# A transformer block's last stage: the MLP of one unit laid between the attention pieces of the next

**Profiler page.** One profiled execution on the slowest core, in us unless ns is written; L12 is line 12 of the kernel. 1 busy time (PEld: TensorE's weight loads), 2 busy tenths in 40 slices (PEclk: granted clock), 3 DMA queues, 4 the chain that ended last, 5 costly groups with the idle time before them and its releaser, 6 DMA issues.

```text
span 897.0 us, 12225 instructions
## 1 busy us (share of the span) xinstructions
PE 775.6 (86%) x4190; PEld 438.0 (49%) x4190; DVE 612.6 (68%) x847; ACT 415.2 (46%) x747; POOL 148.6 (17%) x144
## 2 busy tenths in 40 slices
PE   5888888697999999999999999989859879879867
PEld 5655555474343333333333333244447467567556
DVE  6857867667988988898888888131366475565542
ACT  2232323251027877787777777655313413322331
POOL 6331121131540000000000040011013013022020
PEclk9899999897559999999999999778989999999969
DMA  8400000257651333242425150102110000000000
GB/s 227 150 1 0 1 1 1 94 186 206 150 119 48 89 79 96 69 108 57 108 57 116 49 119 14 64 1 74 49 49 1 1 24 1 1 23 1 1 24 24
DMA packets 25438, 55.72 MB, mean 62 GB/s; under 512 B 4114, under 2 KB 11460, under 8 KB 23860
## 3 DMA queue, kind: packets, MB, share of 16 engines
q1 hardware_dynamic: 22788, 47.62, 19.5%
q0 software_dynamic: 2608, 7.54, 2.9%
HBM read 27.42 MB, written 14.81 MB: 47 GB/s over the span
## 4 chain that ended last, share of the span: by engine, by line
PE 65%; DVE 14%; ACT 12%; DMA 3%; issue 3%; POOL 2%; SPq 1%; ACTq 0%; POOLq 0%; DVEq 0%
PE ps L627 16%; PE ps L863 15%; PE ps L877 15%; ACT probs L1608 7%; PE ps L673 5%; PE ps L990 5%; PE ps L843 3%; DVE negmax_g L1403 3%; DVE negmax L1114 2%; DMA x_tok<-in_x_dram 2%; PE ps L681 2%; DVE tmp L1143 1%; PE ps L675 1%; PE ps L684 1%; POOL xT L490 1%
## 5 line engine op out<-in xcount | busy, mean ns | idle before, releaser
L1403 DVE TENSOR_REDUCE negmax_g<-ps 128x1 f32<-128x1024 f32 x256 | 302.1, 1219 | 44.8 <-PE ps L843 43.1
L1608 ACT ACTIVATE probs<-ps 128x512 f32<-128x512 f32 x512 | 265.9, 606 | 139.9 <-PE ps L863 85.7
L863 PE MATMUL ps<-qs,ks 50*128 50x512 f32 x510 | 197.1, 467 | 22.9 <-ACT probs L1608 17.2
L843 PE MATMUL ps<-ka,qa 48*128 48x512 f32 x448 | 182.9, 480 | 0.8 <-DVE negmax_g L1403 0.8
L863 PEld LDWEIGHTS ps<-qs,ks 50*128 50x128 f32 x510 | 85.7, 191 | 186.6 <-ACT probs L1608 154.5
L877 PE MATMUL ps<-probs,v_grp 128*32 128x512 f32 x1024 | 142.3, 629 | 0.0
L843 PEld LDWEIGHTS ps<-ka,qa 48*128 48x128 f32 x448 | 76.7, 190 | 12.6 <-DVE negmax_g L1403 5.3
L1143 DVE RECIPROCAL tmp<-ps 128x512 f32<-128x512 f32 x16 | 53.6, 3353 | 38.9 <-PE ps L684 38.9
L490 POOL TENSOR_TENSOR xT<-xh,xT 128x512 fp32r<-128x512 f32 x32 | 40.2, 1279 | 237.6 <-ACT xh L1500 122.5
L673 PE MATMUL ps<-qT,kbd 128*128 128x512 f32 x192 | 61.9, 449 | 10.8 <-ACT maxT L1522 7.5
L1114 DVE TENSOR_REDUCE negmax<-ps 128x8 f32<-128x512 f32 x64 | 43.9, 690 | 28.8 <-PE ps L627 28.6
(11 more groups left out here) (173 smaller groups left out, 851.8 us busy)
## 6 DMA issues: line engine op xcount, KB each, us to landing
qs<-qa SPq DMA_DIRECT2D x14, 384.0 KB, 6.5
ks<-ka SPq DMA_DIRECT2D x14, 384.0 KB, 7.3
q_parts<-parts SPq DMA_DIRECT2D x8, 512.0 KB, 3.7
k_parts<-parts SPq DMA_DIRECT2D x8, 512.0 KB, 5.2
att_sums<-sums POOLq DMA_DIRECT2D x16, 256.0 KB, 2.7
qa<-q_parts SPq DMA_DIRECT2D x28, 128.0 KB, 3.1
ka<-k_parts SPq DMA_DIRECT2D x28, 128.0 KB, 2.7
x_tok<-in_x_dram SPq DMA_DIRECT2D x4, 512.0 KB, 12.1
```

Of the source, the lines that this page charges most:

```text
L843: mm = nc.tensor.matmul(ps[:, 4 + 2 * h + k, :], q_at[rows, slot, q * P:(q + 1) * P], k_at[rows, slot, k * CH:(k + 1) * CH], start=True, s ...
L863: nc.tensor.matmul(ps[:, score_bank(u), :], ks[b][rows, j // 2, kb * P:(kb + 1) * P], qs[b][rows, j // 2, ch * CH:(ch + 1) * CH], start=Tr ...
L1403: nc.vector.tensor_reduce(negmax_g[:, h * QT // 2 + at:h * QT // 2 + at + 1], ps[:, 4 + 2 * h:6 + 2 * h, :].rearrange("p a n -> p (a n)"), ...
L1608: nc.scalar.activation(probs[:, (s % 2) * HG + HEADS[i], :], ps[:, score_bank(u), :], ACT.Exp, scale=SCALE).then_inc(sa_exp_done, 1)
```

**Old kernel.**

| What | Value |
|---|---|
| median of 3 runs | 899.34 us (899.03 to 900.5) |
| profiled execution: its own time, its span | 898.63 us, 897.0 us |
| TensorE matmuls busy (PE) | 775.6 us, 86% |
| VectorE (DVE), ScalarE (ACT), GpSimd (POOL) busy | 612.6, 415.2, 148.6 us |
| chain that ended last, by engine | PE 65%, DVE 14%, ACT 12% |
| reciprocal of a normalisation (DVE), mean | 3353 ns |
| 128x512 exponential of the cross-attention (ACT), mean | 597 ns |
| 128x512 GELU (ACT), mean | 689 ns |

**Task.**

```python
def mha(q_in, k_in, v_in, ...):      # 16 heads of 16 features
    scores = einsum('bqhd,bkhd->bhqk', Q, K) / sqrt(DH)
    attn = softmax(scores, axis=-1)
    return einsum('bhqk,bkhd->bqhd', attn, V).reshape(Bq, Lq, D) @ ow + ob

x = L0_xcond(x, ctx, cond)                          # first cross-attention block
xn = ada_ln(x, t_emb, ln1_g, ln1_b, aff1_w, aff1_b)
x = x + mha(xn, xn, xn, ...)                        # self-attention, 1024 keys
x = x + mha(x, ctx, ctx, ...)                       # cross-attention, 64 keys
xn = ada_ln(x, t_emb, ln2_g, ln2_b, aff2_w, aff2_b)
h = gelu(xn @ ffn_w1 + ffn_b1)                      # 256 -> 1024, exact GELU
x = x + (h @ ffn_w2 + ffn_b2)                       # 1024 -> 256
```

**Change tried.** The MLP is cut into single hidden blocks (`hidden`, one of eight) and single output pieces (`mlp_out`, one of eight), and TensorE takes them between the pieces of the next unit's cross-attention: scores, shift, weights and weighted sums, and output projection. The last two output pieces of a unit go into the next iteration. `attend` is split into `weights` and the weighted sums, and unit 0's attention stands ahead of the loop. VectorE, ScalarE and GpSimd get the matching order; on VectorE the row norm is split into a beginning and an end. The scores of the last stage and of the first cross-attention rotate over four banks instead of two. The self output projection writes banks 0 and 1 instead of 2 and 3, and for all units but the first reads a buffer of its own (`selfT`). In the last of the eight halves of the self-attention the heads of a step come in the order 0, 1, 2, 3 instead of 0, 2, 1, 3; heads of even and odd number lie in different row halves.

```diff
@@ -61,6 +61,12 @@
 LEAD = 6
+def heads_of(half):
+
+    return (0, 1, 2, 3) if isinstance(half, int) and half == NG * NB - 1 else HEADS
+
...
         w_q0 = at("w_q0", 16384, [2, DB, D], F32R)
         w_p0 = at("w_p0", 17408, [2, DB, D], F32R)
+        selfT = at("selfT", 16384, [2, DB, CH], F32R)
         v_grp = at("v_grp", 16384, [NB, TB, HG, 2 * DH])
         attT = at("attT", 18432, [NB, DB, CH])
...
+        def self_out(c, b):
+
+            return outT[b] if (c, b) == UNITS[0] else selfT
+
         def token_rows(c, b, first=0, n=QB):
...
@@ -595,14 +606,15 @@
                     elif (c, b) == (0, 1):
                         bias_cross(0, 0)
             for i, (c, b) in enumerate(UNITS):
-                if i + 1 < len(UNITS):
-                    low_cross(*UNITS[i + 1])
+                after = UNITS[i + 1] if i + 1 < len(UNITS) else None
                 root(px, c, b)
+                if after:
+                    low_cross(*after)
                 low_rows(p4, "hT_high", "hT_low", c, b)
-                if i + 1 < len(UNITS):
-                    bias_cross(*UNITS[i + 1])
                 pool.wait_ge(px["normed"][b], c + NC + 1)
                 add_bias("L1_xcond_ffn_b2", c, b, p4["b2_added"])
+                if after:
+                    bias_cross(*after)
         @block.tensor
...
@@ -642,16 +654,16 @@
                     if i % 2:
                         last.then_inc(done[b], 1)
-            def scores(ph, c, b, blocks=range(QB)):
+            def scores(ph, c, b, blocks):
                 pe.wait_ge(ph["q_high"][b], (c + 1) * DB)
                 pe.wait_ge(ph["q_low"][b], (c + 1) * DB)
                 for i in blocks:
                     for d in range(DB):
                         u = i * DB + d
-                        if u >= 2:
-                            pe.wait_ge(ph["max_done"][b], c * QB * DB + u - 1)
-                        products(bank(b, u % 2), lambda l, _: qT[b][:, l, d, i * P:(i + 1) * P],
+                        if u >= 4:
+                            pe.wait_ge(ph["max_done"][b], c * QB * DB + u - 3)
+                        products(bank(b, u % 4), lambda l, _: qT[b][:, l, d, i * P:(i + 1) * P],
                                  lambda r, _: kbd[:, r, b, d, :], 1).then_inc(ph["s_full"][b], 1)
             def shift(ph, n, b):
...
@@ -662,11 +674,11 @@
                     last = nc.tensor.transpose(turned[:, i * P:(i + 1) * P], max_parts[:, b, i, :], ident_h[:])
                 last.then_inc(ph["maxT_full"][b], 1)
-            def attend(ph, a, c, b, d):
+            def weights(ph, c, b, first, last):
                 pe.wait_ge(ph["maxT_ready"][b], c + 1)
-                for k in range(PB):
-                    p = d * PB + k
+                for p in range(first, last):
+                    d, k = p // PB, p % PB
                     if p >= 2:
                         pe.wait_ge(ph["exp_done"][b], c * NP + p - 1)
                     for l, r in PRODUCTS:
@@ -674,6 +686,9 @@
                                          start=(l == 0 and r == 0), stop=False)
                     nc.tensor.matmul(bank(b, p % 2), pick[:, p].rearrange("r e k -> r (e k)"), maxT[:, b, :],
                                      start=False, stop=True).then_inc(ph["st_full"][b], 1)
+
+            def attend(ph, a, c, b, d):
+
                 pe.wait_ge(ph["exp_done"][b], c * NP + (d + 1) * PB)
                 if d > 0:
                     pe.wait_ge(ph["out_step"], ((c * NB + b) * DB + d) * 3 - 1)
...
@@ -849,7 +866,7 @@
             def score(half, b, s, i):
-                u, j = s * HG + i, HEADS[i]
+                u, j = s * HG + i, heads_of(half)[i]
                 ch, kb = s // TB, s % TB
                 if u == TURN_SLOT + 2:
                     if not isinstance(half, int) or half < LAST:
...
@@ -954,48 +971,47 @@
             def out_self(c, b):
                 pe.wait_ge(p4["outT_ready"][b], (c + 1) * DB)
-                pe.wait_ge(p4["y_ready"][b], c * 2)
-                project_rows(outT[b], w_out[:, 0], b, 2, p4["so_full"])
+                pe.wait_ge(p4["hid_taken"][b], c * FB)
+                project_rows(self_out(c, b), w_out[:, 0], b, 0, p4["so_full"])
             def turn_cross(c, b):
                 pe.wait_ge(p4["x2_ready"][b], (c + 1) * 2)
-                pe.wait_ge(p4["hid_taken"][b], c * FB)
                 transpose_rows(token_rows(c, b), b, 0, px["xT_full"])
             def query_cross(c, b):
                 n = c + NC
                 pe.wait_ge(px["xT_high"][b], n * 2 * DB + DB)
+                pe.wait_ge(p4["y_ready"][b], c * 2)
                 project(w_out[:, 1], b, 2, px["q_full"], (px["xT_low"][b], (n + 1) * DB))
             def out_cross(c, b):
                 pe.wait_ge(px["outT_ready"][b], (c + NC + 1) * DB)
                 project_rows(outT[b], w_out[:, 2], b, 2, px["o_full"])
-            def hidden(c, b, part):
-                for f in range(part * HF, (part + 1) * HF):
-                    if f >= 2:
-                        pe.wait_ge(p4["hid_taken"][b], c * FB + f - 1)
-                    products(bank(b, f % 2), lambda l, d: w_1[:, l, d, f * P:(f + 1) * P],
-                             lambda r, d: xT[:, r, b, d, :], DB,
-                             (p4["hT_low"][b], (c + 1) * DB) if f == 0 else None).then_inc(p4["hid_full"][b], 1)
-
-            def mlp_out(c, b, part):
-
-
+            def hidden(c, b, f):
+
+                if f == 0:
+                    pe.wait_ge(w_split, 2 * 8)
+                    pe.wait_ge(p4["hT_high"][b], c * 2 * DB + DB)
+                else:
+                    pe.wait_ge(p4["hid_taken"][b], c * FB + f - 1)
+                products(bank(b, f % 2), lambda l, d: w_1[:, l, d, f * P:(f + 1) * P],
+                         lambda r, d: xT[:, r, b, d, :], DB,
+                         (p4["hT_low"][b], (c + 1) * DB) if f == 0 else None).then_inc(p4["hid_full"][b], 1)
+
+            def mlp_out(c, b, f):
+
+                pe.wait_ge(p4["hid_low"][b], c * FB + f + 1)
                 for i in range(QB):
-                    for f in range(part * HF, (part + 1) * HF):
-                        if i == 0:
-                            pe.wait_ge(p4["hid_low"][b], c * FB + f + 1)
-                        for k, (l, r) in enumerate(PRODUCTS):
-                            last = nc.tensor.matmul(bank(b, 2 + i // 2)[:, (i % 2) * D:(i % 2 + 1) * D],
-                                                    hidT[b][:, f % HF, l, i * P:(i + 1) * P], w_2[:, r, f, :],
-                                                    start=(f == 0 and k == 0 and i % 2 == 0),
-                                                    stop=(f == FB - 1 and k == len(PRODUCTS) - 1 and i % 2 == 1))
-                    if part == 0:
-                        if i == QB - 1:
-                            last.then_inc(p4["hid_used"], 1)
-                    elif i % 2:
+                    for k, (l, r) in enumerate(PRODUCTS):
+                        last = nc.tensor.matmul(bank(b, 2 + i // 2)[:, (i % 2) * D:(i % 2 + 1) * D],
+                                                hidT[b][:, f % HF, l, i * P:(i + 1) * P], w_2[:, r, f, :],
+                                                start=(f == 0 and k == 0 and i % 2 == 0),
+                                                stop=(f == FB - 1 and k == len(PRODUCTS) - 1 and i % 2 == 1))
+                    if f == FB - 1 and i % 2:
                         last.then_inc(p4["y_full"][b], 1)
+                    elif f < HF and i == QB - 1:
+                        last.then_inc(p4["hid_used"], 1)
             def start_last(s):
@@ -1015,32 +1031,61 @@
             attend_group(NG - 1, 0, 1, (NG - 1, 1))
             attend_group(NG - 1, 1, 0, None, start_last)
             pe.wait_ge(vbd_ready, 2)
+            shift(px, NC, 0)
+            for d in range(DB):
+                weights(px, NC, 0, d * PB, (d + 1) * PB)
+                attend(px, 1, NC, 0, d)
+            pe.wait_ge(sa_exp_done, HALVES * STEPS * HG)
+            for ch in range(NC):
+                pe.wait_ge(sums_taken[ch], HALVES)
+            out_cross(0, 0)
             for i, (c, b) in enumerate(UNITS):
+                former = UNITS[i - 1] if i > 0 else None
                 after = UNITS[i + 1] if i + 1 < len(UNITS) else None
-                shift(px, c + NC, b)
-                for d in range(DB):
-                    attend(px, 1, c + NC, b, d)
-                if i > 0:
-                    mlp_out(*UNITS[i - 1], 1)
-                else:
-                    pe.wait_ge(sa_exp_done, HALVES * STEPS * HG)
-                    for ch in range(NC):
-                        pe.wait_ge(sums_taken[ch], HALVES)
-                out_cross(c, b)
+                n, e = (after[0] + NC, after[1]) if after else (None, None)
+                if former:
+                    mlp_out(*former, 6)
                 if after:
                     out_self(*after)
+                if former:
+                    mlp_out(*former, 7)
```

(205 more changed lines are left out.)

2 lines of the change are left out of this document (removed).

**Estimate beforehand.** TensorE, working in written order, was taken to set the last stage's pace, with about 10.4 us of waiting a unit. 899.3 - 25 (filled waits) - 9 (last unit) - 2 (head order) = 863 us, range 852 to 876.

**Effect.** Run time went down by 4.7%.

The changed kernel takes 858.34 us in the median of 4 runs; the kernel before takes 899.92 us in the runs beside it. The ratio is 0.953, with a 95% interval from 0.949 to 0.957. The profiled execution took 858.12 us, its span is 856.5 us.

A forecast was written before the change was run, and what follows sets the result against it.

The forecast's parts named there:

- The main cause: Last stage: TensorE's waits inside one unit's attention chain get filled by the other unit's sixteen MLP pieces, 25 us in all.
- The size per unit: Intervals between cross output projections: some 8.5 of about 10.4 us waiting filled, in each of three, 25 us.
- The end: Last unit: four output pieces cover the 5.76 us normalisation wait and slow transposes behind it, estimated at 9 us.
- The four banks: Scores: four banks remove the alternation with the maxima; counted inside the 10.4 us of waiting, no separate gain.
- The head order: Last half of the self attention: alternate row halves may bring 2 us.
- The function switches: ScalarE: four a unit instead of two, 1.28 us each, mostly beside TensorE's work; with normalisations, strongest slower way, 903 us.

**Why the prediction was right.**

**The main cause, and it was the one forecast: TensorE's waits between the links of one unit's attention were filled with the MLP of the unit before.** In the last stage, TensorE's time without a running matmul, from the first cross output projection to the end of the matmuls, fell from 37.6 us (234.3 less 196.7 busy) to 11.0 us (197.6 less 186.6). With the MLP's new places alone, and neither the banks nor the head order, this stretch already took 27 us less (207.6), and the kernel took 0.971 of the time before (0.960 to 0.982). With the banks and the head order alone it took 0.989 (0.980 to 0.998).

**The size per unit.** The forecast was that 8.5 of some 10.4 us of waiting in each of three intervals would go, 25 us. The intervals between the cross output projections became 12.8, 9.5 and 10.9 us shorter; 5.9 us of the first is MLP work that moved to the end of the stage, so 27.3 us were gained. That this is so near the forecast is in part luck. The 10.4 us were read from a stretch of 71 us, longer than one unit; TensorE stood still for 8.0, 10.1 and 10.3 us in the three intervals, and of these 28.3 us 20.5 went, not 25. The other 6.8 us are shorter busy time, which the forecast did not count. The mean granted clock of the three is the same before and after (0.97), and the scores, whose alternation with the maxima the forecast had placed inside the waiting, are 3.2 us of it; the rest was not taken apart. Some 2 to 3 us of each interval still wait; in the second and third 1.6 us of it are for the low parts of the transposed rows that GpSimd makes.

**The end.** The last unit has no following unit to lie beside; 9 us were forecast from covering its normalisation by four output pieces. The stage from the last cross output projection to the end became 3.6 us shorter while it took in 5.9 us of MLP, a gain of 9.5 us. With the cover alone taken away the wait of 5.76 us came back, with slow matmuls behind it: 6.5 us in the profile. Of the other 3 us 1.5 are two waits of the MLP output for its low parts (0.74 us each), which the single pieces no longer have.

**The four banks.** The prediction counted them inside the intervals, as an end of the alternation with the maxima, and did not see what they do. In the old order they gain 0.8 us in this stretch; with the MLP's new places they gain 10 (197.6 us against 207.6). There the split of the first hidden block into its high and low part stands ahead of the maxima, and GpSimd's two bias additions held it for 2.5 us; with two banks TensorE then waited 2.3 to 2.5 us in the scores of each interval, with four it had two more groups to run ahead. A part of the 10 us goes with the granted clock, 0.95 over the stretch with two banks and 0.97 with four. When GpSimd's additions were moved behind that split, the kernel with two banks took 197.7 us for the stretch, as with four, in one run. So in this order four banks are worth that much only because they stand between TensorE and a held VectorE.

**The head order.** 2 us were forecast. Score pairs on alternate row halves do overlap (0.50 instead of 0.73 us a pair), for 1.3 us in the last steps; with the old order put back the whole kernel took 858.3 us, no measurable difference. The stretch from the first self output projection to the first shift of the maxima did fall by 2.5 us, at granted clocks of 0.83 and, before, 0.82; with the old order put back it was 52.6 us instead of 52.3, but at 0.87, so what of the 2.5 us is the order's beyond the 1.3 was not separated. The first unit's attention fell by 1.5 us (21.4 to 19.9) with either order, so that is not the head order's: the three traces with two banks have slow matmuls in it (granted clock 0.87, against 0.92 and 0.98 with four), the four traces with four banks have none, and why is open.

**The function switches.** They were named as the price and as a way to a slower kernel. ScalarE does carry 2.5 us more per unit, and its switches stand right beside the exponentials that TensorE needs; in none of the three intervals does the trace show a TensorE wait on an exponential. One switch did reach TensorE: in the first interval it stands for 1.28 us ahead of the first GELU, behind that a cast that GpSimd's additions held for 2.6 us, and TensorE waited 1.29 us in the scores. The pieces between the links are long enough: a hidden block and eight plus eight small matmuls of the weighted sums take about 3.4 us, and from the end of one exponential through switch, GELU and switch to the next is 3.3 us (690.91 to 694.22).

**The sum.** 27.3 and 9.5 us in the last stage and 4.0 us ahead of it, less 0.3 us earlier, make the 40.5 us between the two spans (897.0 and 856.5); the forecast had 36. Of the 4.0 us the runs give 1.3 to the head order.

**What to carry to other kernels.**

Where an engine that works in written order is 84% busy and its waits are many and short, look for a second chain that is independent of the first (here another sequence's MLP, with PSUM banks of its own) and write its pieces between the links, each about as long as the wait it covers; the list of who waited for whom tells the links and the lengths. Count a part's worth in the new order and not in the old: extra banks that gained 0.8 us before were worth 10 us, part of it through the clock, once the order had put a slow instruction ahead of them. And before more buffers are added, see whether the slow instruction is held by another engine: moving that engine's work gave the same time in the last stage with half the banks.

**What the runs showed of the hardware that was not expected.**

GpSimd's additions on SBUF (2.4 us each) held VectorE instructions on SBUF to about their end: a cast of 0.20 us took 2.21, a subtraction of 0.69 us took 2.74. Reductions that read PSUM ran beside the same additions at their usual 0.7 us. The Trainium skill gives a rule for this on the page "SBUF — State Buffer" (section "SBUF: two separate sides"): the two engines share a pair of ports, locked for a whole instruction, against VectorE work in a performance mode that uses two ports or, where GpSimd reads SBUF, with two SBUF inputs. The traces agree with it in the times above, though no view tells in which mode VectorE ran the cast; the move of GpSimd's additions, which brought the subtraction back to 0.69 us, bears it out.

A function switch cost ScalarE little more than its table load: 1.31 us from the end of an exponential (690.91) to the start of the GELU (692.22). The Trainium skill, page "ScalarE: Activation LUTs" (section "What ACT_TABLE_LOAD costs"), gives about 1283 ns for the load, which the trace shows as 1.28 us, and a drain of about 1380 ns beside it, which does not appear here; the measured 1.31 us decides.
